# Layer 2's experts on two batches sorted together, and other orders of the steps

## The edit

- Two batches are one unit of layer 2's feed-forward: eight tiles of tokens are ranked, scattered, read back and gathered together, in 8 + 8 - 1 = 15 tiles. There are 52 units. Normalizing and picking experts run twice in the pre part, once for each batch, and each waits for its own batch of x (`x_ready`).
- The selection is kept in bf16; ranks and totals are counted with bf16 ones and a bf16 causal matrix, and the matmul with ones covers all later tiles at once.
- The row of biases is added to all tiles of a bank by one matmul (`add_row_to_all`, and one `add_row` per tile in the projections) where each tile or part had its own.
- In the post part of layer 1's feed-forward, the experts use two PSUM banks where a layer-2 core runs beside it; those slots have no fillers.
- All order strings from the fourth slot on are new.

```diff
-TILES = NT + NE - 1
+PT = 2 * NT
+TILES = PT + NE - 1
...
+def add_row_to_all(nc, m, out, name, a=0, b=None):
+    i, at, n = m.row_at[name]
+    n = (n if b is None else b) - a
+    row = m.rowparts[:, at + a:at + a + n].unsqueeze(1).to_broadcast([P, NT, n])
+    return nc.tensor.matmul(out.rearrange("p (t n) -> p t n", t=NT), m.three[:, i, :], row, start=False, stop=True,
+                            skip_group_check=True)
...
+def norm_notes(lane):
+    return lane.note("norm_step"), lane.note("pow_done"), lane.note("norm_ready")
...
+def gate_notes(lane):
+    return lane.note("exped"), lane.note("gate_step"), lane.note("chosen")
...
@@ project_heads @@
             for src_T, weight, s, z in srcs:
                 ins = nc.tensor.matmul(lane.at[:, s:z], src_T[:, t * P:(t + 1) * P], weight[:, s:z],
-                                       start=True, stop=row is None)
-                if row is not None:
-                    ins = add_row(nc, m, lane.at[:, s:z], row, s, z)
+                                       start=s == 0, stop=True, skip_group_check=s > 0)
+            if row is not None:
+                ins = add_row(nc, m, lane.at[:, 0:srcs[-1][3]], row, 0, srcs[-1][3], skip_group_check=True)
...
@@ l1_ffn_post's experts @@
+    banks = (lane.at, bank(m, 5)) if lane.spare else (lane.at,)
+    N = len(banks)
...
-            pe.wait_ge(lane.taken, f + u)
+            pe.wait_ge(lane.taken, f + max(u - N + 1, 0))
...
@@ l2_ffn_pre @@
-    normalize(nc, m, lane, m.x[b], s.h, out_T=s.hT)
-    chosen = gates(nc, m, lane, s.hT, m.weight["l2f_rw"], "l2f_rb", 1, False, a.sel)
     sel = a.sel[:, :, :]
+    norms, routes = norm_notes(lane), gate_notes(lane)
+    for i in range(2):
+        normalize(nc, m, lane, m.x[b + i], s.both[i], out_T=s.hT, begun=lane.x_ready(b + i), again=i, held=norms)
+        chosen = gates(nc, m, lane, s.hT, m.weight["l2f_rw"], "l2f_rb", 1, False, sel[:, i * NT:(i + 1) * NT, :],
+                       again=i, held=routes)
...
-        for t in range(NT):
-            nc.tensor.matmul(ranks[:, t, :], m.weight["causalT"], sel[:, t, :], start=(t == 0), stop=True,
-                             skip_group_check=True)
-            for after in range(t + 1, NT):
-                nc.tensor.matmul(ranks[:, after, :], m.weight["ones"], sel[:, t, :], start=False, stop=True,
-                                 skip_group_check=True)
-            ins = nc.tensor.matmul(totals, m.weight["ones"], sel[:, t, :], start=False, stop=True, skip_group_check=True)
+        for t in range(PT):
+            nc.tensor.matmul(ranks[:, t, :], m.causalb, sel[:, t, :], start=(t == 0), stop=True, skip_group_check=True)
+            ins = nc.tensor.matmul(counts[:, t + 1:PT + 1, :], m.onesb, sel[:, t, :].unsqueeze(1).to_broadcast([P, PT - t, NE]),
+                                   start=False, stop=True, skip_group_check=True)
...
-        for t in range(NT):
-            nc.gpsimd.indirect_dma_start(m.sorted_in[:, :], bass.IndirectOffsetOnAxis(ap=m.row_of[b][:, t:t + 1], axis=0),
-                                         s.h[:, t, :], None).then_inc(scattered, 16)
+        for t in range(PT):
+            nc.gpsimd.indirect_dma_start(m.sorted_in[:, :], bass.IndirectOffsetOnAxis(ap=m.row_of[b // 2][:, t:t + 1], axis=0),
+                                         s.both[t // NT][:, t % NT, :], None).then_inc(scattered, 16)
...
@@ l2_ffn_post @@
     def gpsimd(pool):
-        yield 0.0
-        for t in range(NT):
-            nc.gpsimd.indirect_dma_start(s.h[:, t, :], None, m.sorted_out[b % 2][:, :],
-                                         bass.IndirectOffsetOnAxis(ap=m.row_of[b][:, t:t + 1], axis=0)).then_inc(back, 16)
+        for i in range(2):
+            yield 1.0 * i
+            for t in range(NT):
+                at = m.row_of[b // 2][:, i * NT + t:i * NT + t + 1]
+                nc.gpsimd.indirect_dma_start(h[:, i * NT + t, :], None, m.sorted_out[b // 2][:, :],
+                                             bass.IndirectOffsetOnAxis(ap=at, axis=0)).then_inc(back[i], 16)
...
@@ macaron @@
-        units = [(sub, b) for sub in range(len(SUBS)) for b in range(B)]
+        units = [(sub, b) for sub in range(len(SUBS)) for b in range(0, B, 2 if names[sub] == "l2_ffn" else 1)]
...
+            def x_ready(sub):
+
+                def of(b):
+                    at = kept_at(sub, b) if sub > 0 else -1
+                    if at == k:
+                        return lambda eng: ends.kept.get(b, ends.post)(eng)
+                    if at == k - 1:
+                        return lambda eng: before.kept.get(b, before.post)(eng)
+                    return nothing
+
+                return of
```

More of the change, by code:

```diff
@@ L58 @@
      ("rope_sin", NT * 4), ("neg_half", NT), ("half", NT * 32), ("ones", P),
-     ("fills", NT), ("tiles", TILES)],
+     ("fills", PT), ("tiles", TILES)],
     [("ip_T", NI), ("pv", 4 * DV), ("l0_qkv", 3 * D), ("l0_out", D),
@@ L148, in __init__ @@
         self.pre = self.core = self.post = self.read = nothing
-        self.lane, self.left = None, Left(None, nothing)
+        self.lane, self.left, self.kept = None, Left(None, nothing), {}
 class Lane:
@@ L323, in vector @@
         n = Count()
+        if begun is not None:
+            begun(dve)
+        if again > 0:
+            n.up(again * (2 * NT + 1))
+            dve.wait_ge(norm_ready, again * NT)
         if ready is not None:
@@ L365, in tensor @@
         for t in range(NT):
-            pe.wait_ge(norm_ready, NT if gain is not None else t + 1)
+            pe.wait_ge(norm_ready, again * NT + (NT if gain is not None else t + 1))
             ins = nc.tensor.transpose(lane.at[:, t * P:(t + 1) * P], dst[:, t, :], m.weight["ident"])
@@ L699, in tensor @@
             ins = nc.tensor.matmul(lane.at[:, t * P:(t + 1) * P], oT[:, t * P:(t + 1) * P], weight,
-                                   start=True, stop=row is None)
-            if row is not None:
-                ins = add_row(nc, m, lane.at[:, t * P:(t + 1) * P], row)
+                                   start=t == 0, stop=True, skip_group_check=t > 0)
+        if row is not None:
+            ins = add_row_to_all(nc, m, lane.at, row)
         ins.then_inc(lane.filled, 1)
@@ L717, in out_project, with gates @@
     return lane.taken, f + 2
-def gates(nc, m, lane, src_T, weight, row, k, keep_probability, sel):
+def gate_notes(lane):
+    return lane.note("exped"), lane.note("gate_step"), lane.note("chosen")
+GATE_STEPS = 9
+def gates(nc, m, lane, src_T, weight, row, k, keep_probability, sel, again=0, held=None):
     w = lane.w
     f = lane.fills(1)
-    shifted, exped, gate_step, chosen = lane.note("shifted"), lane.note("exped"), lane.note("gate_step"), lane.note("chosen")
+    exped, gate_step, chosen = held or gate_notes(lane)
     lg = lane.at[:, 0:NT * NE].rearrange("p (t e) -> p t e", t=NT)
@@ L732, in tensor @@
         for t in range(NT):
-            nc.tensor.matmul(lg[:, t, :], src_T[:, t * P:(t + 1) * P], weight, start=True, stop=False)
-            ins = add_row(nc, m, lg[:, t, :], row)
+            nc.tensor.matmul(lg[:, t, :], src_T[:, t * P:(t + 1) * P], weight, start=t == 0, stop=True,
+                             skip_group_check=t > 0)
+        ins = add_row_to_all(nc, m, lane.at[:, 0:NT * NE], row)
         ins.then_inc(lane.filled, 1)
@@ L1549, in tensor @@
             t, e0 = divmod(u, 2)
-            pe.wait_ge(lane.taken, f + u)
-            nc.tensor.matmul(lane.at, s.hT[:, t * P:(t + 1) * P], m.weight["l1f_exp"][:, e0 * HW:(e0 + 1) * HW],
+            pe.wait_ge(lane.taken, f + max(u - N + 1, 0))
+            nc.tensor.matmul(at(u), s.hT[:, t * P:(t + 1) * P], m.weight["l1f_exp"][:, e0 * HW:(e0 + 1) * HW],
                              start=True, stop=False)
-            add_row(nc, m, lane.at, "l1f_exp_b", e0 * HW, (e0 + 1) * HW).then_inc(lane.filled, 1)
+            add_row(nc, m, at(u), "l1f_exp_b", e0 * HW, (e0 + 1) * HW).then_inc(lane.filled, 1)
     def vector(dve):
@@ L1787, in l2_ffn_pre @@
     s = m.pre
-    normalize(nc, m, lane, m.x[b], s.h, out_T=s.hT)
-    chosen = gates(nc, m, lane, s.hT, m.weight["l2f_rw"], "l2f_rb", 1, False, a.sel)
     sel = a.sel[:, :, :]
-    f = lane.fills(4)
+    norms, routes = norm_notes(lane), gate_notes(lane)
[3 more added lines that the diff above has]
+                       again=i, held=routes)
+    groups = [range(i, min(i + 4, TILES)) for i in range(0, TILES, 4)]
+    f = lane.fills(1 + len(groups))
     step, placed, sorted_in = (lane.note(n) for n in ("step", "placed", "sorted_in"))
[L1793 to L1796, removed]
+    scattered, all_scattered = m.scattered, m.scatters.up(16 * PT)
+    counts = lane.at[:, 0:(PT + 1) * NE].rearrange("p (t e) -> p t e", e=NE)
+    ranks, totals = counts[:, 0:PT, :], lane.at[:, PT * NE:(PT + 1) * NE]
     def tensor(pe):
@@ L1823, in vector @@
         dve.wait_ge(lane.filled, f + 1)
-        nc.vector.tensor_tensor(q.over, totals.unsqueeze(2).to_broadcast([P, NE, NT]),
```

(171 more changed lines are left out.)

392 lines of the change are left out of this document (138 added, 254 removed), and 8 rows, old and new, of the table SLOT_ORDERS.

## The computation

```python
x = x + 0.5 * _L1_ffn_ref(_layernorm(x), ...)     # all eight experts on all tokens, two kept
x = x + 0.5 * _L2_ffn_ref(_layernorm(x), ...)
x = x + _L2_attn_ref(_layernorm(x), ...)
x = x + 0.5 * _L2_ffn_ref(_layernorm(x), ...)
x = x + 0.5 * _L3_ffn_ref(_layernorm(x), ...)
...
def _L2_ffn_ref(x, router_w, router_b, w1, b1, w2, b2):
    logits = jnp.einsum('bsd,de->bse', x, router_w) + router_b
    top1 = jnp.argmax(jax.nn.softmax(logits, axis=-1), axis=-1)
    out = jnp.zeros_like(x)
    for i in range(8):
        h = jnp.einsum('bsd,df->bsf', x, w1[i]) + b1[i]
        a, g = jnp.split(h, 2, axis=-1)
        y = jnp.einsum('bsh,hd->bsd', a * jax.nn.sigmoid(g), w2[i]) + b2[i]
        out = out + jnp.where((top1 == i)[..., None], y, 0.0)
    return out
```

## Baseline

| | before |
|---|---|
| median of 3 runs | 3075.64 us (3075.11 to 3081.56) |
| the profiled execution | 3074.71 us, span 3072.9 us |
| PE busy | 2677.2 us (87%) |
| DVE busy | 2224.5 us (72%) |
| ACT busy | 1702.3 us (55%) |
| POOL busy | 794.3 us (26%) |
| mean granted clock of TensorE | 0.949 |
| loads of expert weights | 88 of 836 KB |

### Its profile

The page is one execution under the profiler, slowest core; times in us unless marked ns, Lnnn a source line. Parts: engine busy times, 40 slices in busy tenths (PEclk is TensorE's granted clock), DMA queues, the critical chain, the costliest instruction groups (busy, mean ns, idle before and its releaser), DMA issues.

```text
span 3072.9 us, 66477 instructions
## 1 busy us (share of the span) xinstructions
PE 2677.2 (87%) x25741; PEld 1740.9 (57%) x25741; DVE 2224.5 (72%) x5320; ACT 1702.3 (55%) x4158; POOL 794.3 (26%) x810
## 2 busy tenths in 40 slices
PE   6878898898888888988778988899988889899998
PEld 3556665544455544568755886565653332466665
DVE  4766568788877677765666447889877777788883
ACT  2344443566622467543476435667765666677773
POOL 1010001111112211112222115646431112555550
PEclk8878998899999999999999999999998899999999
DMA  3623310000000000048500664100100000101001
GB/s 109 229 42 70 68 50 1 1 1 1 1 1 1 1 1 1 14 145 292 188 5 14 216 228 152 25 19 15 29 15 3 1 1 1 25 17 27 17 19 27
DMA packets 134803, 159.51 MB, mean 52 GB/s; under 512 B 82901, under 2 KB 109781, under 8 KB 132954
## 3 DMA queue, kind: packets, MB, share of 16 engines
q1 hardware_dynamic: 131962, 150.08, 16.0%
q0 software_dynamic: 2048, 4.20, 0.4%
q10 hardware_dynamic: 480, 0.98, 0.1%
HBM read 106.53 MB, written 30.61 MB: 45 GB/s over the span
## 4 chain that ended last, share of the span: by engine, by line
PE 43%; DVE 25%; ACT 10%; issue 8%; POOL 5%; DMA 3%; SPq 0%; POOLq 0%; DVEq 0%; ACTq 0%
DVE nm L1221 6%; PE ps L1180 4%; ACT hand L529 3%; PE ps L565 3%; PE ps L2157 3%; PE ps L1157 3%; PE ps L1121 3%; PE ps L1955 2%; PE ps L2323 2%; PE ps L642 2%; POOL ss L2234 2%; PE ps L418 2%; PE ps L263 2%; DVE pre L2243 2%; PE ps L2460 1%
## 5 line engine op out<-in xcount | busy, mean ns | idle before, releaser
L1221 DVE TENSOR_REDUCE nm<-ps 128x2 f32<-128x256 f32 (+2 forms) x704 | 424.2, 636 | 75.7 <-PE ps L1121 50.1
L1270 ACT ACTIVATE core<-ps 128x512 f32<-128x512 f32 x672 | 359.4, 589 | 87.5 <-PE ps L1162 47.1
L359 POOL TENSOR_TENSOR rstd<-ve,weights 128x4 f32<-128x4 f32 x80 | 83.2, 1040 | 934.3 <-DVE ve L336 869.9
L2229 POOL TENSOR_TENSOR pre<-pre,sin 128x512 f32<-128x512 f32 x128 | 234.5, 1852 | 223.3 <-ACT pre L2200 196.0
L1121 PE MATMUL ps<-hand 128*128 128x128 bf16 (+4 forms) x1024 | 246.5, 316 | 46.6 <-DVE nm L1221 41.2
L529 ACT COPY hand<-ps 64x512 bf16<-64x512 bf16 x336 | 194.9, 580 | 129.2 <-PE ps L565 79.3
L1157 PE MATMUL ps<-hand 128*128 128x128 bf16 (+4 forms) x1024 | 225.0, 308 | 18.6 <-ACT hand L529 13.7
L2363 ACT ACTIVATE core<-ps,nm 128x128 f32<-128x128 f32 x512 | 182.5, 381 | 64.0 <-DVE nm L2380 63.0
L2234 POOL TENSOR_TENSOR ss<-ss,weights 128x16 f32<-128x16 f32 x64 | 195.8, 3060 | 71.1 <-DVE ss L2249 69.3
L2157 PE MATMUL ps<-weights,pre 128*128 128x512 f32 x384 | 202.1, 629 | 7.9 <-ACT pre L2203 4.9
L263 PE MATMUL ps<-identb 128*128 128x256 bf16 x1180 | 184.3, 285 | 18.8 <-PEq L3014 14.3
(11 more groups left out here) (351 smaller groups left out, 6649.0 us busy)
## 6 DMA issues: line engine op xcount, KB each, us to landing
hand<-in_experts SPq DMA_DIRECT2D x72, 836.0 KB, 5.8
shear<-post SPq DMA_DIRECT2D x64, 256.0 KB
core<-in_experts SPq DMA_DIRECT2D x16, 836.0 KB, 8.6
core<-shear SPq DMA_DIRECT2D x128, 64.0 KB, 2.2
hand<-hand SPq DMA_DIRECT2D x16, 512.0 KB, 4.4
hand<-hand SPq DMA_DIRECT2D x16, 384.0 KB, 5.6
pre<-sorted_in SPq DMA_DIRECT2D x8, 704.0 KB, 5.0
sorted_out<-core SPq DMA_DIRECT2D x88, 64.0 KB, 2.2
```

Of the source, the lines that this page charges most:

```text
L1221: nc.vector.tensor_reduce(nm_of(unit), src, AX.X, ALU.max, negate=True).then_inc(negmax, 1)
L1270: nc.scalar.activation(prob8[:, i % PROBS, 0:w], m.ps[:, RING[at % NR], 0:w], ACT.Exp).then_inc(ring_out, 1)
L2229: ins = nc.gpsimd.tensor_tensor(o[:, :, :, z:z + hl], x[:, :, :, y0:y0 + hl], sn[:, t, :, z:z + hl].unsqueeze(2).to_broadcast([P, 2, LH, h ...
```

## On the chip

The edit saved 3.0% of the run time.

The changed kernel takes 2983.41 us (median of 4 runs, 2974.77 to 2989.91) against 3075.38 us for the kernel before; the ratio is 0.970, with a 95% interval from 0.9667 to 0.9733. It is 92 us faster.

What follows compares the result with a forecast made beforehand. TensorE was taken to bound layer 2's feed-forward stretches. 3075.6 less 112 us removed plus 15 us new idle time gave 2979; some old idle time going too made 2970 us likeliest, 8 in 10 between 2910 and 3040.

Steps and rivals of the forecast that it cites:

- The limit: In layer 2's two feed-forward stretches TensorE sets the pace, busy 171.56 and 180.06 of 200 us; DMA does not become the limit.
- Tiles: Layer 2's expert matmuls: 88 tiles become 60, and the missing 28 at 2.67 us save 75 us of TensorE, on the path.
- Rank counts: Counting ranks on TensorE falls from 3.7 us per batch to 3 us per pair, saving about 17 us over eight batches.
- Row additions: One row addition for all tiles instead of one per tile, at 0.22 us each, saves an estimated 20 us over the kernel.
- The serial sort: The second pair's sort waits for the previous step's last batch; mostly covered, it adds 15 us idle time over both sublayers.
- old idle time: Part of TensorE's 48 us idle in layer 2's feed-forward stretches may go with four slots fewer, moving 2979 to 2970 us.
- The slower outcome that was feared: Serial sort uncovered: four merged slots each wait 41 us, 164 us against 112 saved, about 3128 us; chance of slower 0.07.
- The new orders: The new order of steps elsewhere counts as nothing, with an uncertainty of some 30 us.

## Review

### Why the prediction came out right

**The main cause of the measured 92 us is TensorE's work on 28 of 88 expert tiles, in a form in which that work sets the pace.** With that work alone put back into the changed kernel, 69 us of the gain were lost, give or take some 13 (ratio to before 0.9924 in place of 0.970; 65 us by the medians). With the order strings of before put back in the slots outside layer 2's feed-forward, the changed kernel gained another 23 us, to 0.9626 or 115 us faster than before; if the two add up, which was not run, the tiles are 69 of these 115 us. The other 46 belong to the remainder of the change: the rank counts, the four slots fewer, the 28 loads of weights, the second PSUM bank and the new strings of the sort's own slots, none of which was run alone.

*The limit.* The prediction said that TensorE sets the pace in both feed-forward stretches of layer 2, being busy about 88% of 400 us. For the changed kernel this is right: when the expert matmuls of 28 tiles were put back, the stretches grew by 64 us for 72 us of TensorE's work. For the kernel before it holds less. There, with the same 28 tiles left out, TensorE had 57 us less to do and the stretches shrank by 27 us only; and of the busy time that the prediction read, 18.7 us were fillers. The Trainium skill advises, in "Perfetto Trace Analysis", section "Optimization Strategies", to keep the matmul engine busy and, where it waits, to optimize what it waits for. The trace agrees in these two stretches: with 28 tiles less in eight slots TensorE waited 30 us longer, and half of the saved work went into that. In other stages a shorter TensorE gave nothing, as the row additions below show.

*Tiles.* Predicted: 28 tiles at 2.67 us, 75 us. Put back into the changed kernel, they cost 69 us. The busy time of the two matmul lines fell by 88 us, 3.1 us per tile, where the prediction read 2.67. A part of that is the clock: in the kernel before, 16 matmuls of the hidden layer took 2.0 us in a window with a granted clock of 1.00 (1400 to 1425 us) and 2.5 us in one with 0.80 (1425 to 1450), against the 1.78 us that were read; the rest is not explained. The prediction did not say that the tiles gain less without the merging: with 60 tiles in the old eight slots and the old order strings the kernel gained 32 us only, as TensorE's idle time in the two stretches rose from 52 to 82 us. How much of that comes from strings made for 11 tiles stays open.

*Rank counts.* Predicted 17 us, at 3 us per pair in bf16. Their busy time fell from 27.61 to 2.23 us, 0.56 us per pair, 25 us in all. The mechanism held, the size was too small; how much of it lay on the path was not measured by itself.

*Row additions.* Predicted 20 us over the kernel. This step failed. With one addition for all tiles in place of one per tile, and nothing else changed, the kernel gained 0.1% (0.3% faster to 0.05% slower), although these additions were busy 27 us less by their own line in the changed kernel. The price was read from the wrong row: the 0.22 us at 1358.98 belong to a 512-column addition in layer 1's experts, which the change does not merge. Of the merged ones most were 8, 128 or 256 columns wide, and one addition for all is as wide as those it replaces together (mostly 384 or 512 columns; 0.38 us each by the median against 0.22 before). What busy time was saved moved the end by nothing that can be measured; why is only argued: TensorE is busy 87% of the span before but only 43% of the chain of waits over it (VectorE is 25%), and a shorter matmul in a wait that other engines end is only more idle time.

*The serial sort.* Predicted: the way from normalizing the last batch of the step before, over scatter and reload, to the first expert of the second pair grows from 41 us to some 46, mostly covered by the first pair's tiles, with 15 us of new idle time in both sublayers; less some 9 us of old idle time, a net of 6 us more. In the trace it took 45 us in the first sublayer, and TensorE idled 21 of 51 us there; in the second the chain of waits does not pass through it. Over both stretches TensorE's idle time fell from 52.3 to 44.2 us, and with the fillers counted as idle from 71.0 to 44.2. The length was right and the net too dear: the chain passes through one reload of sorted rows where it passed through five. The slower outcome that was feared, 41 us of idle time in each of four slots, did not come.

*The new orders.* Predicted as nothing, give or take 30 us. This term missed too, inside those 30 us. They cost 25 us: the kernel before with the new strings alone, in the slots without layer 2's feed-forward, took 3093.99 us (ratio 1.0083, 17 to 34 us slower), and the changed kernel without them there took 2954.00 us in place of 2983.41.

So the time fell into the range although three terms missed: layer 2's stretches gave 125 us where the terms for them (75 + 17 - 15 + 9) came to 86, the orders took back 25, and the 20 us of the row additions never came. The misses cancelled nearly, and that the sum came within 14 us is luck. What was right for the reason given is the term of the tiles.

### What to carry to other kernels

Count a removed matmul as time only in the stage where its engine is the last to finish: with TensorE busy 82 and 87% of two stretches, 28 tiles of work put back there cost 69 us, while the row additions, with TensorE busy 87% of the whole span, gave nothing that could be told from zero. When padding is cut, look at the serial rounds (sort, scatter, reload, gather) too: cut in eight rounds, the same tiles gave 32 us, as the engine waited longer, though with orders not made for it. And when a change comes with a new order of everything, time the order by itself: here it cost 25 us, about a fifth of what the rest gained.

### What the runs showed of the hardware

Counting with float32 operands was dearer than its size says: 224 records took 27.61 us, 64 bf16 ones 2.23 us, although the latter write up to 64 columns where the former write 8.

A wait costs TensorE twice. Behind the serial sort its first 32 expert matmuls took 6.07 us, where 16 take 1.79 us at full clock; two windows of the changed kernel, at the end of that wait:

```profile
1423.00:1440.00 17.00, 7.57 (x43) 6.02 (x43) 2.44 (x8) 3.17 (x8) 5.42 (x6) 0.74 0.74 256
1440.00:1445.00 5.00, 5.00 (x26) 5.00 (x26) 4.43 (x13) 1.34 (x5) 4.63 (x4) 0.52 1.11 462
```

The granted clock is 0.52, nearly all of it at the lower of its two levels (1.2 of 2.4 GHz), while the engine is fully busy again. The Trainium skill says in "TensorE: Matmul & The Clock Gate", section "Part 1: The HAM clock gate", that the chip lets through all pulses of the clock or half of them, by how busy the engine has been of late. The trace agrees with its 0.52 behind a stretch in which TensorE was busy 7.57 of 17 us.

A 64 KB store is not short when weights are being loaded: with 60 tiles in the old form a store took 9.60 us to land, against a median of 1.7 us over that execution. The window around it in that run shows why it may be so, as the DMA engines are full and move 417 GB/s, with five loads of 836 KB issued in it:

```profile
1417.00:1428.00 11.00, 4.33 (x20) 2.67 (x18) 2.83 (x14) 1.80 (x4) 1.05 (x1) 0.64 1.03 417
```
